# VectorE's mask of an adjacency tile moved behind the z pass, in a graph-attention and expert kernel

## The chip, the cores and the metric

The kernel runs on one core of a Trainium2 chip. Times are device microseconds (us) of one launch; lower is better. Engines are named as in the profile: PE (TensorE matmul), DVE (VectorE), ACT (ScalarE), POOL (GpSimd), SP (SyncE, which here only issues transfers).

## The reference

The graph-attention half, which is all that the change touches, for N = 2048 nodes and width 256:

```python
s1 = Wh1 @ a_w; s2 = Wh2 @ a_w
e = s1[:, None] + s2[None, :] + a_b
e = where(e >= 0, e, 0.2 * e)              # leaky relu
e = where(adj > 0, e, -9e15)               # mask by the adjacency matrix
att = softmax(e, axis=1)
x = x + att @ (h @ fc_w + fc_b)            # h = layernorm(x)
```

Behind it come a layer norm and a mixture of eight experts (top 2 of them per row).

## The kernel before

The 2048 rows of the attention matrix are worked in 16 tiles of 128 rows x 2048 columns. The five engines run their own programs side by side and wait for each other on semaphores; the order within an engine is the order in which the code is written. For tile u:

- SP loads adjacency tile u into one of two buffers `adj_sb[u % 2]`, once the z pass of tile u-2 has read that buffer.
- DVE `mask(u)` (L866) turns it in place into 0 or -9e15 (128x2048, one SBUF input).
- DVE `spread_s2(u)`, the **z pass** (L876), adds the row `s2_rows` to it, writes `z` and its row maximum (two SBUF inputs, 128x2048).
- ACT `relu_row(u)` and `relu(u, half)` (L540, L546) make `relu_part`, the part above zero, in two halves of 1024 columns.
- POOL `leaky(u)` computes two 128x1 values (`e_max` L427, `neg_max` L430), then adds `relu_part` to `z`: columns 0 to 1023 (**first addition**, 128x1024) and 1024 to 1535 (**second addition**, 128x512), both L435. DVE `leaky_rest(u)` (L896) adds the last 512 columns.
- ACT `exponent(u, half)` (L558) makes `probs`; its second half waits for POOL's second addition and for `leaky_rest(u)`.
- PE `turn(u, q)` (L1258) transposes `probs` in four quarters into PSUM banks; ACT `round_turned(u, q)` (L520) copies each out as `pt_hi` (the last as `pt_full`); DVE `rest_turned(u, q)` (L881) makes the remainder `pt_lo` for q = 0, 1, 2; PE `attend(u, q)` (L1277, L1272) multiplies with the value rows.
- DVE `finish_rows(u)` (L887, L889) divides by the row sums and adds to x; `statistics(u)` (L830) begins the next layer norm.

The function `attention(t, ...)` is one round of each engine. DVE's round t holds work on several tiles: `leaky_rest(t+1)`, `rest_turned(t, 2)`, `finish_rows(t-1)`, `mask(t+3)`, `statistics(t-1)`, `rest_turned(t+1, 0)`, z pass of t+3, `rest_turned(t+1, 1)`. ACT's round t is `exponent(t+1, 0)`, `round_turned(t, 2)`, `relu_row(t+2)`, `relu(t+2, 0)`, `round_turned(t, 3)`, `exponent(t+1, 1)`, `round_turned(t+1, 0)`, `relu(t+2, 1)`, `round_turned(t+1, 1)`. PE's round t is `attend(t, q)` and `turn(t+1, q)` for q = 0 to 3. Rounds 2 to 11 are a hardware loop on DVE, ACT and PE; the others are written out.

The z pass of t+3 may overwrite `z` only once `exponent(t+1, 1)` has read it; `masked(t+3)` holds the waits for that and for the mask.

Of the kernel before, what the change touches and what calls it, by code (L numbers as in the profile page):

```python
# [32 lines left out]
def graph_attention_experts(nc, x, adj, gnn_w, a_w, a_b, fc_w, fc_b, gate_w, gate_b, w1, b1, w2, b2, out):  # L33
    N, D = x.shape
    E, _, FF = w1.shape
    T = N // P
    DB = D // P
# [30 lines left out]
    with ctx:  # L68
# [723 lines left out]
        def _(vec):  # L792
# [36 lines left out]
            def statistics(t):  # L829
                vec.bn_stats(stats[:, bass.ds(t, 1), :], x_sb[:, bass.ds(t, 1), :]).then_inc(ln_step, 1)  # L830
# [32 lines left out]
            def mask(t, par, turn):  # L863

                vec.wait_ge(adj_in[par], 16 * turn + 16)
                vec.tensor_scalar(adj_sb[:, par, :], adj_sb[:, par, :], 0.0, MASKED, ALU.is_le, ALU.mult)\  # L866
                    .then_inc(mask_ready, 1)

            def masked(t):
                vec.wait_ge(mask_ready, t + 1)  # L870
                if not isinstance(t, int) or t > 1:
                    vec.wait_ge(probs_ready, 2 * t - 2)

            def spread_s2(t, par):

                vec.tensor_tensor_reduce(z[:, par, :], adj_sb[:, par, :], s2_rows[:, :], 1.0, -3.0e38,  # L876
                                         ALU.add, ALU.max, z_max[:, par:par + 1]).then_inc(z_ready, 1)

            def rest_turned(t, q):
                vec.wait_ge(pt_hi_ready, FULL_Q * t + q + 1)  # L880
                vec.tensor_tensor(pt_lo[:, q, :], turn_bank[q][:, :], pt_hi[:, q, :].bitcast(F32), ALU.subtract)\  # L881
                    .then_inc(pt_lo_ready, 1)

            def finish_rows(t, par):

                vec.wait_ge(attn_psum, t + 1)
                vec.reciprocal(row_rcp[:, bass.ds(t, 1)], attn_bank[par][:, D:D + 1]).then_inc(rcp_ready, 1)  # L887
                vec.wait_ge(rcp_ready, t + 1)
                vec.scalar_tensor_tensor(x_sb[:, bass.ds(t, 1), :], attn_bank[par][:, 0:D].unsqueeze(1),  # L889
                                         row_rcp[:, bass.ds(t, 1)], x_sb[:, bass.ds(t, 1), :],  # L890
                                         ALU.mult, ALU.add).then_inc(x1_ready, 1)

            def leaky_rest(t, par):

                vec.wait_ge(relu_ready, 3 * t + 3)
                vec.tensor_tensor(z[:, par, POOL_COLS:N], z[:, par, POOL_COLS:N], relu_part[:, POOL_COLS:N], ALU.add)\  # L896
                    .then_inc(e_rest_ready, 1)

            def attention(t, par, half):
                static = isinstance(t, int)  # L900
                here = not static or t >= 0
                following = not static or t + 1 < T
                ahead = not static or t + 3 < T
                if following and (not static or t > 0):
                    leaky_rest(t + 1, 1 - par)
                if here:
                    rest_turned(t, 2)
                if not static or t > 0:
                    finish_rows(t - 1, 1 - par)
                if ahead:  # L910
                    mask(t + 3, 1 - par, half + (3 + par) // 2)
                    masked(t + 3)
                if not static or t > 0:
                    vec.wait_ge(x1_ready, t)
                    statistics(t - 1)
                if following:
                    rest_turned(t + 1, 0)
                if ahead:
                    spread_s2(t + 3, 1 - par)
                if following:  # L920
                    rest_turned(t + 1, 1)

            def rest_value(t):

                vec.wait_ge(v_hi_ready, t + 1)
                vec.tensor_scalar(s1_pos[:, t:t + 1], value_bank[t % 4][:, D:D + 1], ab_col[:, :], 1 - SLOPE,
                                  ALU.add, ALU.mult).then_inc(s1_ready, 1)
                if t < SPLIT_T:
                    vec.tensor_tensor(v_lo[:, t, 0:D], value_bank[t % 4][:, 0:D], v_hi[:, t, 0:D].bitcast(F32),
                                      ALU.subtract).then_inc(v_ready, 1)  # L930
# [19 lines left out]
            leaky_rest(1, 1)  # L950
            masked(2)
            spread_s2(2, 0)
            rest_value(12)
            rest_turned(0, 0)
            rest_value(13)
# [2 lines left out]
                rest_value(t)  # L958
            for t in range(0, 2):
                attention(t, t % 2, t // 2)  # L960
            with vec.Fori(1, T // 2 - 2) as k:
                for par in range(2):
                    attention(2 * k + par, par, k)
            for t in range(T - 4, T - 1):
                attention(t, t % 2, t // 2)

            row_moments(1, EARLY_ROWS)
# [516 lines left out]
```

## Time and profile before

| what | us |
|---|---|
| median of 3 runs (497.81 to 498.07) | 497.96 |
| the profiled execution, its own time | 497.49 |
| its span, first to last instruction | 495.7 |
| busy in the span: PE / DVE / ACT / POOL | 464.6 / 377.4 / 315.9 / 226.7 |
| start of the z pass of tile 3, of tile 15 | 59.31, 161.95 |

The profiled execution is 0.47 us below the median; 1.8 us of its time lie outside the span. The attention rounds lie between about 54 and 185 us, the experts behind 235 us. Busy time is an average over stages; a matmul's busy time is modelled and overlaps the next, so a busy PE is not PE at its peak.

### The profile page before, as it was taken

What the parts mean: (1) busy time and instruction counts of PE and PEld (TensorE: products, weight loads), DVE (VectorE), ACT (ScalarE), POOL (GpSimd) and SP (SyncE); (2) the same over time, 40 slices, a digit from 0 to 9 for tenths busy, and PEclk for the clock granted to TensorE, in tenths of its full rate; (3) what the DMA queues carried; (4) which work ended last, traced back from release to release, by engine and by line L of the source; (5) the groups of instructions that cost most, each with busy time, mean ns of one, the idle gap of its engine ahead of it and who ended that gap; (6) DMA issues with size and microseconds to landing.
All of it is one profiled execution on the core that took longest, in us unless ns stands there. A gap on an engine that the chain in (4) does not pass through costs nothing.

```text
span 495.7 us, 10859 instructions
## 1 busy us (share of the span) xinstructions
PE 464.6 (94%) x3569; PEld 435.8 (88%) x3569; DVE 377.4 (76%) x640; ACT 315.9 (64%) x550; POOL 226.7 (46%) x235
## 2 busy tenths in 40 slices
PE   7599999999999999986999999999999999999992
PEld 7587899888989994976999999999999999999981
DVE  5978799999999763893697878787877777556670
ACT  1566887776868754102676666666666666679980
POOL 2308475554646400086325555555555544456312
PEclk9989999999999999998999999999999999999996
DMA  7406354454539009972112222222222222231000
GB/s 252 168 21 234 129 202 181 169 212 140 241 132 333 2 1 301 350 241 64 44 12 44 43 42 42 42 34 41 43 38 41 39 34 29 38 42 35 15 5 0
DMA packets 28402, 50.52 MB, mean 102 GB/s; under 512 B 3619, under 2 KB 23029, under 8 KB 26325
## 3 DMA queue, kind: packets, MB, share of 16 engines
q1 hardware_dynamic: 20884, 40.83, 23.6%
q0 software_dynamic: 7488, 9.32, 11.6%
q8 instruction: 16, 0.26, 0.2%
q14 instruction: 14, 0.11, 0.1%
HBM read 41.74 MB, written 9.31 MB: 103 GB/s over the span
## 4 chain that ended last, share of the span: by engine, by line
PE 49%; DMA 1%; DVE 1%; issue 1%; ACT 0%; POOLq 0%; POOL 0%; DVEq 0%; ACTq 0%
PE bank L1434 22%; PE bank L1396 18%; PE bank L1413 5%; PE bank L1379 2%; PE bank L1439 2%; DMA out<-y_sb,add_now 1%; DMA x_rows<-xn_dram,gather_now 1%; POOLq L68 0%; DVE h_lo L1139 0%; DVE w_lo L1114 0%; DVE w_lo L1094 0%; DVE h_hi L1137 0%; ACT w_hi L520 0%; POOL x_rows L469 0%; ACT y_sb L736 0%
## 5 line engine op out<-in xcount | busy, mean ns | idle before, releaser
L485 POOL DMA_INDIRECT out<-y_sb,add_now x39 | 71.4, 1832 | 108.2 <-ACT y_sb L736 91.3
L726 ACT ACTIVATE h_full<-bank,b_cols 128x256 f32<-128x256 f32 (+1 forms) x184 | 69.6, 445 | 50.4 <-DVE h_lo L1139 48.3
L520 ACT ACTIVATE w_hi<-w_sb 128x1024 fp32r x76 | 78.1, 1059 | 14.9 <-PE bank L1396 13.0
L1434 PE MATMUL bank<-w_hi,h_hi 128*128 128x256 f32 x304 | 86.6, 285 | 0.9 <-DVE w_lo L1114 0.9
L1434 PE MATMUL bank<-w_lo,h_hi 128*128 128x256 f32 x304 | 86.0, 283 | 0.0
L1434 PE MATMUL bank<-w_hi,h_lo 128*128 128x256 f32 x304 | 85.9, 283 | 0.0
L1396 PE MATMUL bank<-xt_hi,w_hi 128*128 128x256 f32 x256 | 74.4, 291 | 0.0
L435 POOL TENSOR_TENSOR z<-z,relu_part 128x1024 f32<-128x1024 f32 (+1 forms) x32 | 67.6, 2114 | 13.3 <-ACT relu_part L546 13.3
L1396 PE MATMUL bank<-xt_hi,w_lo 128*128 128x256 f32 x256 | 72.9, 285 | 0.0
L1396 PE MATMUL bank<-xt_lo,w_hi 128*128 128x256 f32 x256 | 72.8, 285 | 0.0
L1114 DVE TENSOR_TENSOR w_lo<-w_sb,w_hi 128x1024 fp32r<-128x1024 f32 x44 | 52.0, 1223 | 23.0 <-ACT w_hi L520 22.9
L1277 PE MATMUL bank<-v_hi,pt_hi 128*128 128x258 f32 x192 | 58.4, 304 | 5.6 <-DVE pt_lo L881 4.7
L1434 PEld LDWEIGHTS bank<-w_hi,h_hi 128*128 128x128 f32 x304 | 58.3, 192 | 1.1 <-issue 1.1
L1434 PEld LDWEIGHTS bank<-w_lo,h_hi 128*128 128x128 f32 x304 | 58.3, 192 | 0.0
L1434 PEld LDWEIGHTS bank<-w_hi,h_lo 128*128 128x128 f32 x304 | 58.3, 192 | 0.0
L1137 DVE CAST h_hi<-h_full 128x512 fp32r<-128x512 f32 x78 | 34.5, 442 | 29.9 <-PE bank L1434 26.1
L1139 DVE TENSOR_TENSOR h_lo<-h_full,h_hi 128x512 fp32r<-128x512 f32 x78 | 54.4, 697 | 2.7
L1277 PE MATMUL bank<-v_hi,pt_lo 128*128 128x258 f32 x192 | 54.3, 283 | 0.0
L1277 PE MATMUL bank<-v_lo,pt_hi 128*128 128x258 f32 x192 | 53.9, 281 | 0.0
L469 POOL DMA_INDIRECT x_rows<-xn_dram,gather_now x39 | 42.6, 1092 | 24.1 <-issue 14.5
L1396 PEld LDWEIGHTS bank<-xt_hi,w_hi 128*128 128x128 f32 x256 | 49.7, 194 | 0.2 <-ACT h_full L726 0.2
L1396 PEld LDWEIGHTS bank<-xt_lo,w_hi 128*128 128x128 f32 x256 | 49.6, 194 | 0.0
(205 smaller groups left out, 1076.8 us busy)
## 6 DMA issues: line engine op xcount, KB each, us to landing
adj_sb<-adj SPq DMA_DIRECT2D x16, 1024.0 KB, 4.8
w_sb<-L_ffn_W SPq DMA_DIRECT2D x16, 512.0 KB, 5.6
w_sb<-L_ffn_W SPq DMA_DIRECT2D x8, 1024.0 KB, 12.2
x_sb<-x SPq DMA_DIRECT2D x4, 512.0 KB, 5.8
out<-x_sb SPq DMA_DIRECT2D x4, 512.0 KB, 6.1
xn_dram<-xn SPq DMA_DIRECT2D x4, 512.0 KB, 5.3
x_rows<-xn_dram,gather_now POOLq DMA_INDIRECT x39, 2.9
out<-y_sb,add_now POOLq DMA_INDIRECT x39, 3.9
```

What stands on the lines that cost most here:

```text
L435: pool.tensor_tensor(z[:, par, cols], z[:, par, cols], relu_part[:, cols], ALU.add)\
L469: pool.indirect_dma_start(out=x_rows[:, par, h, :], out_offset=None, in_=xn2_dram, in_offset=bass.IndirectOffsetOnAxis(ap=gather_now[:, pa ...
L485: pool.indirect_dma_start(out=out, out_offset=bass.IndirectOffsetOnAxis(ap=add_now[:, par, h:h + 1], axis=0), in_=y_sb[:, par, h, :], in_o ...
L520: return act.activation(dst, src, ACT.Copy)
L726: act.activation(h_full[:, b % 2, i * n:(i + 1) * n], h_bank[k][:, i * n:(i + 1) * n], ACT.Relu, bias=b1_cols[:, bass.ds(e * FB + m * b + ...
L1114: vec.tensor_tensor(lo[:, rows, :].unsqueeze(1), w2_sb[:, bass.ds(e, 1), rows, :], hi[:, rows, :].bitcast(F32).unsqueeze(1), ALU.subtract) ...
L1137: vec.tensor_copy(hi, full).then_inc(h_hi_ready, 1)
L1139: vec.tensor_tensor(h_lo[:, blocks, cols], full, hi.bitcast(F32), ALU.subtract)\
L1277: mm = pe.matmul(attn_bank[par][:, 0:DX], left[:, q, cols], right[:, block_j, :], start=(block_j == 0 and n == 0), stop=False)
L1396: mm = pe.matmul(h_bank[b][:, i * TILE:(i + 1) * TILE], left[:, d, cols], right[:, par, d, :], start=(n == 0), stop=(n == len(passes) - 1))
L1413: mm = pe.matmul(h_bank[k][:, i * P:(i + 1) * P], w1_full[:, d, cols], xt_full[:, par, d, 0:P], start=(d == 0), stop=(d == DB - 1))
L1434: mm = pe.matmul(y[:, 0:D], left[:, fb, rows], right[:, fb, :], start=(fb == 0 and right is hi and left is h_hi), stop=False)
```

## The change

`mask` leaves the place behind `finish_rows` in round t, where it prepared tile t+3 for the z pass of the same round. It now stands right behind the z pass and prepares tile t+4, for the z pass of the next round. Tile 3's mask goes to the stage ahead of the rounds, behind the z pass of tile 2. The waits in `masked(t+3)` move from ahead of `statistics` to ahead of the z pass. DVE's hardware loop over rounds 2 to 11 is written out; the loops of the other engines stay.

```diff
                 if not static or t > 0:
                     finish_rows(t - 1, 1 - par)
-                if ahead:
-                    mask(t + 3, 1 - par, half + (3 + par) // 2)
-                    masked(t + 3)
-                if not static or t > 0:
                     vec.wait_ge(x1_ready, t)
                     statistics(t - 1)
                 if following:
                     rest_turned(t + 1, 0)
                 if ahead:
+                    masked(t + 3)
                     spread_s2(t + 3, 1 - par)
+                if not static or t + 4 < T:
+                    mask(t + 4, par, half + 2)
                 if following:
                     rest_turned(t + 1, 1)
...
             masked(2)
             spread_s2(2, 0)
+            mask(3, 1, 1)
             rest_value(12)
...
-            with vec.Fori(1, T // 2 - 2) as k:
-                for par in range(2):
-                    attention(2 * k + par, par, k)
-            for t in range(T - 4, T - 1):
+            for t in range(2, T - 1):
                 attention(t, t % 2, t // 2)
```

DVE's order in one written-out round before (round 1): `rest_turned(1, 1)`, `leaky_rest(2)`, `rest_turned(1, 2)`, the two rows of `finish_rows(0)`, mask of tile 4, `statistics(0)`, `rest_turned(2, 0)`, z pass of tile 4 (two instructions), `rest_turned(2, 1)`.

```order
L881 TENSOR_TENSOR pt_lo<-bank,pt_hi 128x512
L896 TENSOR_TENSOR z<-z,relu_part 128x512
L881 TENSOR_TENSOR pt_lo<-bank,pt_hi 128x512
L887 RECIPROCAL row_rcp<-bank 128x1
L889 SCALAR_TENSOR_TENSOR x_sb<-bank,row_rcp,x_sb 128x256
L866 TENSOR_SCALAR adj_sb<-adj_sb 128x2048
L830 BN_STATS stats<-x_sb 128x6
L881 TENSOR_TENSOR pt_lo<-bank,pt_hi 128x512
L876 ISA z,z_max<-adj_sb,s_rows 128x2048
L876 ISA z_max 128x1
L881 TENSOR_TENSOR pt_lo<-bank,pt_hi 128x512
```

DVE's order at the same place of the changed kernel, from the z pass of tile 3 on (the end of round 0, then round 1).

```order
L876 ISA z,z_max<-adj_sb,s_rows 128x2048
L876 ISA z_max 128x1
L866 TENSOR_SCALAR adj_sb<-adj_sb 128x2048
L881 TENSOR_TENSOR pt_lo<-bank,pt_hi 128x512
L896 TENSOR_TENSOR z<-z,relu_part 128x512
L881 TENSOR_TENSOR pt_lo<-bank,pt_hi 128x512
L887 RECIPROCAL row_rcp<-bank 128x1
L889 SCALAR_TENSOR_TENSOR x_sb<-bank,row_rcp,x_sb 128x256
L830 BN_STATS stats<-x_sb 128x6
L881 TENSOR_TENSOR pt_lo<-bank,pt_hi 128x512
L876 ISA z,z_max<-adj_sb,s_rows 128x2048
L876 ISA z_max 128x1
```

The mask (L866) has moved from behind L889 to behind the z pass, so that `rest_turned(t+1, 1)` and `leaky_rest(t+2)` (L896) now come behind it.

The second place is the stage ahead of the rounds. DVE there before, from the z pass of tile 2 to the last `s_pos` (the values s1 of each tile, which ACT and PE wait for).

```order
L876 ISA z,z_max<-adj_sb,s_rows 128x2048
L876 ISA z_max 128x1
L926 TENSOR_SCALAR s_pos<-bank,ab_col 128x1
L881 TENSOR_TENSOR pt_lo<-bank,pt_hi 128x512
L926 TENSOR_SCALAR s_pos<-bank,ab_col 128x1
L881 TENSOR_TENSOR pt_lo<-bank,pt_hi 128x512
L926 TENSOR_SCALAR s_pos<-bank,ab_col 128x1 x2
```

And the same place of the changed kernel.

```order
L876 ISA z,z_max<-adj_sb,s_rows 128x2048
L876 ISA z_max 128x1
L866 TENSOR_SCALAR adj_sb<-adj_sb 128x2048
L925 TENSOR_SCALAR s_pos<-bank,ab_col 128x1
L881 TENSOR_TENSOR pt_lo<-bank,pt_hi 128x512
L925 TENSOR_SCALAR s_pos<-bank,ab_col 128x1
L881 TENSOR_TENSOR pt_lo<-bank,pt_hi 128x512
L925 TENSOR_SCALAR s_pos<-bank,ab_col 128x1 x2
```

The mask of tile 3 now stands ahead of the last four `s_pos` values.

## Rows read from the trace of the kernel before

**Rows 1.** Stretch 96 to 156: length, busy of PE, PEld, DVE, ACT, POOL, clock, DMA.
```profile
96.00:156.00 60.00, 56.56 (x423) 52.94 (x421) 56.78 (x73) 44.72 (x63) 32.69 (x28) 1.00 0.54 198
```

**Rows 2.** DVE, written-out round 12: start, duration, line, operation.
```profile
156.56 0.68 DVE L896 TENSOR_TENSOR z<-z,relu_part 128x512 f32<-128x512 f32 x1
...
157.96 0.48 DVE L889 SCALAR_TENSOR_TENSOR x_sb<-bank,row_rcp,x_sb 128x256 f32<-128x256 f32 x1
158.36 2.62 DVE L866 TENSOR_SCALAR adj_sb<-adj_sb 128x2048 f32<-128x2048 f32 x1
161.01 0.43 DVE L830 BATCH_NORM_STATS2 stats<-x_sb 128x6 f32<-128x256 f32 x1
161.36 0.67 DVE L881 TENSOR_TENSOR pt_lo<-bank,pt_hi 128x512 fp32r<-128x512 f32 x1
161.95 2.32 DVE L876 CUSTOM_DVE_ANT_0 z<-adj_sb,s_rows 128x2048 f32<-128x2048 f32 x1
...
164.20 0.68 DVE L881 TENSOR_TENSOR pt_lo<-bank,pt_hi 128x512 fp32r<-128x512 f32 x1
164.80 0.68 DVE L896 TENSOR_TENSOR z<-z,relu_part 128x512 f32<-128x512 f32 x1
```

**Rows 3.** ACT beside it, relu_row of tile 14 to its second relu.
```profile
156.07 0.29 ACT L540 ACTIVATE relu_max<-z_max,s_pos 128x1 f32<-128x1 f32 x1 [2.08 <-DVE z_max L876]
156.28 1.14 ACT L546 ACTIVATE relu_part<-z,s_pos 128x1024 f32<-128x1024 f32 x1
...
157.79 1.14 ACT L558 ACTIVATE probs<-z,neg_max 128x1024 f32<-128x1024 f32 x1
158.83 0.58 ACT L520 ACTIVATE pt_hi<-bank 128x512 fp32r<-128x512 f32 x1
159.31 1.14 ACT L546 ACTIVATE relu_part<-z,s_pos 128x1024 f32<-128x1024 f32 x1
```

**Rows 4.** POOL, first addition of tile 14, second addition of tile 15.
```profile
157.49 2.40 POOL L435 TENSOR_TENSOR z<-z,relu_part 128x1024 f32<-128x1024 f32 x1 [0.20 <-ACT relu_part L546]
...
168.77 1.28 POOL L435 TENSOR_TENSOR z<-z,relu_part 128x512 f32<-128x512 f32 x1 [0.65 <-ACT relu_part L546]
```

**Rows 5.** DVE, earlier: operations that met additions of POOL, and a mask that met none.
```profile
43.28 1.22 DVE L866 TENSOR_SCALAR adj_sb<-adj_sb 128x2048 f32<-128x2048 f32 x1
...
47.91 0.69 DVE L896 TENSOR_TENSOR z<-z,relu_part 128x512 f32<-128x512 f32 x1 [0.49 <-ACT relu_part L546]
48.52 3.37 DVE L876 CUSTOM_DVE_ANT_0 z<-adj_sb,s_rows 128x2048 f32<-128x2048 f32 x1
...
59.31 2.29 DVE L876 CUSTOM_DVE_ANT_0 z<-adj_sb,s_rows 128x2048 f32<-128x2048 f32 x1
...
62.14 1.17 DVE L896 TENSOR_TENSOR z<-z,relu_part 128x512 f32<-128x512 f32 x1
```

**Rows 6.** POOL at the same times.
```profile
47.95 1.79 POOL L435 TENSOR_TENSOR z<-z,relu_part 128x512 f32<-128x512 f32 x1 [1.08 <-ACT relu_part L546]
...
59.69 3.07 POOL L435 TENSOR_TENSOR z<-z,relu_part 128x512 f32<-128x512 f32 x1 [0.23 <-ACT relu_part L546]
62.71 0.65 POOL L427 TENSOR_TENSOR e_max<-z_max,relu_max 128x1 f32<-128x1 f32 x1
63.43 0.19 POOL L430 TENSOR_TENSOR neg_max<-e_max,minus_one 128x1 f32<-128x1 f32 x1
63.58 2.41 POOL L435 TENSOR_TENSOR z<-z,relu_part 128x1024 f32<-128x1024 f32 x1
```

**Rows 7.** ACT, the first exponent of the rounds.
```profile
53.71 1.15 ACT L558 ACTIVATE probs<-z,neg_max 128x1024 f32<-128x1024 f32 x1 [0.28 <-DVE s_pos L926]
```

**Rows 8.** PE, first matmul of attend(14, 0) and of attend(15, 0).
```profile
170.88 0.37 PE L1277 MATMUL bank<-v_hi,pt_hi 128*128 128x258 f32 x1
...
178.71 0.37 PE L1277 MATMUL bank<-v_hi,pt_hi 128*128 128x258 f32 x1
```

**Rows 9.** The page's line on adjacency transfers: count, KB each, median us to landing.
```profile
adj_sb<-adj SPq DMA_DIRECT2D x16, 1024.0 KB, 4.8
```

## The prediction

> **What bounds the kernel now.** I read the stretches first, then the order of time of DVE, ACT and POOL in one round, then the places in the trace where DVE and POOL met. In the loop rounds DVE and PE are both nearly full [rows 1], so the round has to be walked. DVE's round 12 [rows 2] has no hole, from `leaky_rest` at 156.56 to the next at 164.80: 8.24 us. One operation is out of size in it: the mask takes 2.62, against 1.22 for the same shape at 43.28 [rows 5]. It starts at 158.36, while POOL's first addition runs from 157.49 for 2.40, to 159.89 [rows 4]; 1.22 before the mask's end at 160.98 is 159.76, so it did its work once POOL let go. The ring that sets the round is therefore z pass, `relu_row`, first half of `relu` [rows 3], POOL's first addition, mask, `statistics`, `rest_turned`, z pass. From the z pass of tile 3 (59.31) to that of tile 15 (161.95) there are 12 such rounds, 102.64 us, 8.55 each [rows 5, 2]; the loop rounds are longer than the written-out one. PE alone would need less: when DVE has no more masks, its rounds are 178.71 - 170.88 = 7.83 apart [rows 8].
>
> **Who blocks whom.** This is what the change hangs on. Three kinds of DVE operation meet POOL's additions in the trace, and one waits for the other whole:
> - z pass: 3.37 at 48.52 against 2.29 at 59.31; the first met the addition that ended at 47.95 + 1.79 = 49.74 [rows 5, 6].
> - `leaky_rest`: 1.17 at 62.14 against 0.68 [rows 5, 2]; it ended at 63.31, and 0.68 before that is 62.63, 0.13 before the recorded end of the addition (59.69 + 3.07 = 62.76).
> - That addition itself took 3.07 instead of 1.28 [rows 6, 4], since it came 0.38 behind a z pass: it worked only from 61.48, 0.12 before the z pass's recorded end.
>
> So whoever comes first keeps the other out, and the way is free some 0.13 before the recorded end. One more row decides: at 47.95 the addition was waiting behind a `leaky_rest` (47.91), and the z pass came right behind that at 48.52. The addition went first and the z pass waited. Back-to-back operations of DVE do not keep POOL out; who has waited longer goes next.
>
> The Trainium skill states this lock too ("SBUF — State Buffer", section "Who interferes with whom"): a DVE operation with two SBUF inputs, or in a 2-port mode, and a GpSimd operation that reads SBUF exclude each other for the whole instruction, whichever issues first. [...]
>
> **The change, part by part.**
>
> Mask, at its new place: straight behind the z pass, where POOL has at most a second addition waiting. Its own time is 1.22, and the next operation issues about 0.08 earlier, as behind the others (z pass 2.32, next at +2.25): 1.14. Its tile is requested when the z pass of two tiles before has ended, a whole round (8.24) earlier, and lands in 4.8 [rows 9]: no wait. Left out of the front of the round, it makes DVE's bare round 1.40 (`leaky_rest` to x1) + 0.51 (x1 0.48, and 0.03 as an estimate for the wait of `statistics` on it) + 0.35 + 0.59 + 2.25 + 1.14 + 0.60 = 6.84 [rows 2], below PE's 7.83. If nothing blocked, PE would set the round.
>
> What is now late is `leaky_rest(t+2)`. Before, it came 0.60 behind the z pass, ahead of POOL's first addition of tile t+3, which starts at 157.49, 1.53 behind the end of a z pass (155.96 = 156.56 - 0.60) [rows 2, 4]. Now the mask lies between. Call M the time at which DVE issues the next operation after the mask. `rest_turned` takes 0.60, so `leaky_rest` asks at M+0.60. POOL's `e_max` and `neg_max` wait for the mask; how fast they follow shows behind the `leaky_rest` of 62.14: DVE's next issue is 63.23, `neg_max` 63.43, addition 63.58 [rows 5, 6], that is M+0.35. The addition goes first, by 0.25 us, and `leaky_rest` waits for all of it. Queued behind `leaky_rest` on DVE are `rest_turned(t+1, 2)`, for which PE waits, and all of the next round; ACT's second exponent waits for it too, and PE's `turn` for that.
>
> The walk from M:
> - first addition M+0.35, lets go at +2.40-0.13 = M+2.62;
> - `leaky_rest`, `rest_turned`, reciprocal 1.40: M+4.02; x1 0.51, `statistics` 0.35: M+4.88;
> - meanwhile `leaky_rest` lands at M+3.30, exponent from 3.35, next issue 1.04 later [rows 3] at 4.39, `round_turned` done at 4.97. So `rest_turned(.., 0)` starts at M+5.02 and the z pass at M+5.61;
> - ACT's second relu starts at 4.87, ends at 6.01, and POOL's second addition asks at M+6.09, 0.48 behind the z pass, as it did at 59.69. It waits for the z pass (5.61 + 2.32 - 0.13 = M+7.80) and goes next, ahead of the mask that DVE issues only then;
> - it lets go 1.15 later, M+8.95; mask 1.14: the next M is at +10.09.
>
> So the round locks itself at 10.09: one wait of the old round (the mask's 1.40) is gone, two new ones (`leaky_rest` 2.02, mask 1.15) are there. It starts in round 0, since z pass and second addition there both hang on the same ACT copy, 0.4 apart. 12 rounds: 12 x 10.09 - 102.64 = **+18.4**. The loop written out is in this: all durations are those of written-out rounds, 0.3 shorter than the mean.
>
> Stage ahead of the rounds: tile 3's mask now delays the last `s_pos`, for which ACT waits at 53.71 [rows 7]; PE's first `attend` waits for the same. No addition runs then (the last ended at 49.74): **+1.1**. Its old place in round 0 gives nothing back, since DVE waited for ACT there.
>
> Tail: behind the last z pass (tile 15) there is no mask, `leaky_rest` comes 0.60 behind it and goes ahead of the addition. But PE is later there. In the locked round `attend(t+1, 2)` can start only when the `rest_turned` behind `leaky_rest` is done: M+3.22+0.73 = 3.95. Half a PE round, two attends and two turns, is about 4.0 (estimate from 7.83), so the next tile's `attend` starts at M+7.95, z+2.3; the following one 7.83 later at z+10.2. Before it was 170.88 - 161.95 = z+8.9 [rows 8, 2]. **+1.2**.
>
> Sum: 497.49 + 18.4 + 1.1 + 1.2 = **518.2**, against the profiled execution, which is 0.47 below the median. Nothing later absorbs it; the experts start from the attention's result.
>
> Bounds. A lead of 0.25 us for POOL is the least sure thing. If `e_max` and `neg_max` take 0.2 longer but still go first, each round grows by that: +2.4. PE idles 2.3 of 10.1 in these rounds; in [rows 1] its clock is 1.00, and no row has such rounds; a lower clock would lengthen PE's pieces on the path: up to +2 more. Upper end 523.
>
> **Rivals.**
> 1. *`leaky_rest` goes free* (DVE gets in ahead of the addition, or the mask ahead of the waiting second addition, which moves `e_max` behind it and opens the way). Then PE sets the round: 12 x 7.83 - 102.64 = -8.7, +1.1 ahead of the rounds, and about +1 at the tail, where PE rather than DVE is behind: 491. For it: 6.84 < 7.83, and a lead of only 0.25. Against: 48.52, where POOL went first. It decides from M+0.35 rising past M+0.60. Chance 0.16.
> 2. *Every other round escapes*: half of both, about 505. Against: the locked round leaves the same order behind that it began with. Chance 0.08.
> 3. *No change*: waits that add up to the old one's 1.4; 497 to 499. Nothing in the walk gives that. Chance 0.04.
> The forecast holds 0.72. A measurement of this kernel tells about 0.2% from no change. Faster 0.17, same 0.03, slower 0.80. The range goes from 503, which takes in most of the second rival, to 523.
>
> **What would show it.** Masks near 2.3 (1.22 + 1.15), `leaky_rest` near 2.7 in rounds 1 to 12, z pass 2.3, second additions near 2.9, first additions 2.4, z passes 10.1 apart, PE waiting for `pt_lo` and `probs` about 2 us a round, first exponent near 54.8. I am wrong if `leaky_rest` stays at 0.7: then masks are 1.2 and PE's rounds 7.8.

## The result, and the profile after

The changed kernel took 519.5 us (median of 4 runs, 517.92 to 519.86) against 497.88 before; ratio 1.0433, 95% interval 1.0416 to 1.0449. It is slower by 21.6 us; the forecast was 518.2, or 20.7 more than the profiled execution before. The profiled execution after is the lowest of the four, 517.92, with a span of 516.2.

DVE in the profile after, in order of time: the z pass of tile 3, then one round in which both new waits stand (a locked round, as the prediction calls it) from the z pass of tile 10 to that of tile 11, then the z pass of tile 15 and what follows it. Columns are start, duration, line, operation; some line numbers are up to three lower than before.

```profile
59.05 2.28 DVE L876 CUSTOM_DVE_ANT_0 z<-adj_sb,s_rows 128x2048 f32<-128x2048 f32 x1
...
119.91 2.28 DVE L876 CUSTOM_DVE_ANT_0 z<-adj_sb,s_rows 128x2048 f32<-128x2048 f32 x1
...
122.12 2.30 DVE L866 TENSOR_SCALAR adj_sb<-adj_sb 128x2048 f32<-128x2048 f32 x1
124.34 0.68 DVE L881 TENSOR_TENSOR pt_lo<-bank,pt_hi 128x512 fp32r<-128x512 f32 x1
124.94 2.67 DVE L896 TENSOR_TENSOR z<-z,relu_part 128x512 f32<-128x512 f32 x1
127.53 0.68 DVE L881 TENSOR_TENSOR pt_lo<-bank,pt_hi 128x512 fp32r<-128x512 f32 x1
...
128.84 0.43 DVE L830 BATCH_NORM_STATS2 stats<-x_sb 128x6 f32<-128x256 f32 x1
129.45 0.69 DVE L881 TENSOR_TENSOR pt_lo<-bank,pt_hi 128x512 fp32r<-128x512 f32 x1 [0.18 <-ACT pt_hi L520]
130.06 2.28 DVE L876 CUSTOM_DVE_ANT_0 z<-adj_sb,s_rows 128x2048 f32<-128x2048 f32 x1
...
180.75 2.28 DVE L876 CUSTOM_DVE_ANT_0 z<-adj_sb,s_rows 128x2048 f32<-128x2048 f32 x1
...
183.56 1.18 DVE L896 TENSOR_TENSOR z<-z,relu_part 128x512 f32<-128x512 f32 x1
```

POOL in the same round: second addition of tile 9, the two 128x1 values and the first addition of tile 10, then its second addition.

```profile
120.39 2.95 POOL L435 TENSOR_TENSOR z<-z,relu_part 128x512 f32<-128x512 f32 x1 [3.48 <-ACT relu_part L546]
123.29 1.18 POOL L427 TENSOR_TENSOR e_max<-z_max,relu_max 128x1 f32<-128x1 f32 x1
124.55 0.19 POOL L430 TENSOR_TENSOR neg_max<-e_max,minus_one 128x1 f32<-128x1 f32 x1
124.69 2.37 POOL L435 TENSOR_TENSOR z<-z,relu_part 128x1024 f32<-128x1024 f32 x1
130.53 2.95 POOL L435 TENSOR_TENSOR z<-z,relu_part 128x512 f32<-128x512 f32 x1 [3.47 <-ACT relu_part L546]
```

The two lists read as a dialogue. The mask (122.12) is held up by the second addition, which had asked at 120.39 and waited for the z pass: 2.30 instead of 1.22. When the mask lets go, `e_max`, `neg_max` and the first addition follow; the addition starts at 124.69, `leaky_rest` asks at 124.94, 0.25 later, and takes 2.67 instead of 0.68. In [rows 2] the mask was the only DVE operation that was held up for long.

What stands behind `leaky_rest` shows in ACT's order of time (its second exponent) and in the waits between 62 and 182 us (columns: engine and line, what it waited for, us in total, times, longest). In the two of the twelve rounds that the first line leaves out, the wait is put down to an addition of POOL.

```profile
127.78 1.15 ACT L558 ACTIVATE probs<-z,neg_max 128x1024 f32<-128x1024 f32 x1 [3.63 <-DVE z L896]
```

```profile
ACT probs L558 <- DVE z L896: 36.4, 10, 3.6
PEld bank L1274 <- DVE pt_lo L881: 27.2, 24, 1.3
PE bank L1274 <- DVE pt_lo L881: 21.5, 24, 1.1
```

PE waits twice a round for `pt_lo`, 21.5 us in all. The stretch that answers to [rows 1] shows it as well: PE 49.14 busy of 60 instead of 56.56, at a clock of 1.00, the 2.4 GHz level, as before.

```profile
96.00:156.00 60.00, 49.14 (x355) 44.63 (x354) 58.46 (x61) 39.01 (x54) 38.70 (x25) 1.00 0.41 151
```

Where the time went, from the two profiled executions: the 12 rounds from the z pass of tile 3 to that of tile 15 take 180.75 - 59.05 = 121.70 instead of 102.64, +19.06. `attend(14, 0)` starts at 190.95, 10.20 behind the last z pass instead of 8.93, +1.27. Ahead of them, the z passes of tiles 2 and 3 are 59.05 - 47.29 = 11.76 apart instead of 10.79, +0.97. Against that, the z pass of tile 2, ahead of the first operation that was moved, starts 1.23 earlier than before (47.29 against 48.52); between 24 and 30 us the clock was 1.00 there and 0.73 before. So `attend(14, 0)` is later by 20.07 in all, and the span ends later by 20.5.

### The profile page after: what moved, and what is told of

Read it like the earlier page. It is cut to its first block, busy times and chain, and to the rows that moved or that the text cites. A ratio compares the mean times of both kernels' runs of the same rounds, so it can differ in the third digit from the quotient of the medians.

```text
span 516.2 us, 10753 instructions
## 1 busy us (share of the span) xinstructions
PE 467.5 (91%) x3569; PEld 435.7 (84%) x3569; DVE 398.2 (77%) x640; ACT 317.4 (61%) x550; POOL 248.4 (48%) x235
## 4 chain that ended last, share of the span: by engine, by line
PE 47%; DMA 1%; DVE 1%; issue 1%; ACT 0%; POOLq 0%; POOL 0%; DVEq 0%; ACTq 0%
PE bank L1431 21%; PE bank L1393 17%; PE bank L1410 5%; PE bank L1376 2%; PE bank L1436 2%; DMA out<-y_sb,add_now 1%; DMA x_rows<-xn_dram,gather_now 1%; POOLq L68 0%; DVE h_lo L1136 0%; DVE w_lo L1111 0%; DVE w_lo L1091 0%; DVE h_hi L1134 0%; ACT w_hi L520 0%; POOL x_rows L469 0%; ACT y_sb L736 0%
## 5 line engine op out<-in xcount | busy, mean ns | idle before, releaser
L435 POOL TENSOR_TENSOR z<-z,relu_part 128x1024 f32<-128x1024 f32 (+1 forms) x32 | 82.9, 2593 | 44.5 <-ACT relu_part L546 44.5
L558 ACT ACTIVATE probs<-z,neg_max 128x1024 f32<-128x1024 f32 x32 | 36.7, 1147 | 45.0 <-DVE z L896 36.4
L1274 PEld LDWEIGHTS bank<-v_hi,pt_hi 128*128 128x128 f32 x192 | 36.3, 189 | 29.3 <-DVE pt_lo L881 27.2
L469 POOL DMA_INDIRECT x_rows<-xn_dram,gather_now x39 | 44.2, 1133 | 24.0 <-issue 14.4
```

The lines of the kernel that those rows point to most:

```text
L435: pool.tensor_tensor(z[:, par, cols], z[:, par, cols], relu_part[:, cols], ALU.add)\
L469: pool.indirect_dma_start(out=x_rows[:, par, h, :], out_offset=None, in_=xn2_dram, in_offset=bass.IndirectOffsetOnAxis(ap=gather_now[:, pa ...
L558: act.activation(probs[:, par, cols], z[:, par, cols], ACT.Exp, bias=neg_max[:, par:par + 1])\
L1274: mm = pe.matmul(attn_bank[par][:, 0:DX], left[:, q, cols], right[:, block_j, :], start=(block_j == 0 and n == 0), stop=False)
```

## The experiments

Two theories and a rival stood against each other. **A**: the order in which DVE and POOL come to their shared way sets the round; `leaky_rest` loses to the first addition and the mask to the second. **B**: what costs is DVE's work, the mask, ahead of the `rest_turned` for which PE waits. **C**: the written-out loop is slow in itself. Runs 1 to 4 are compared with one median of the kernel before (497.38), runs 5 to 7 with another (497.05).

**1. The loop written out alone.** The kernel before with

```diff
-            with vec.Fori(1, T // 2 - 2) as k:
-                for par in range(2):
-                    attention(2 * k + par, par, k)
-            for t in range(T - 4, T - 1):
+            for t in range(2, T - 1):
                 attention(t, t % 2, t // 2)
```

> The kernel before, with DVE's loop over rounds 2 to 11 written out and nothing else changed. Theory A (the slow rounds come from the order in which DVE and POOL reach their shared way: leaky_rest behind POOL's first addition, the mask behind the second): faster than before, since written-out rounds take 8.24 against a mean of 8.55, 12 x 0.31 = 3.7 less, so about 494. Rival C (the written-out loop itself is slow): near 519.

Measured: 494.59, ratio 0.9943 (0.9922 to 0.9964). C falls: written out, the loop is faster. From tile 5 to tile 14 the z passes are 8.32 apart on the mean instead of 8.57. One such round of DVE (z pass, mask, z pass):

```profile
118.39 2.32 DVE L876 CUSTOM_DVE_ANT_0 z<-adj_sb,s_rows 128x2048 f32<-128x2048 f32 x1
...
123.06 2.69 DVE L866 TENSOR_SCALAR adj_sb<-adj_sb 128x2048 f32<-128x2048 f32 x1
...
126.73 2.31 DVE L876 CUSTOM_DVE_ANT_0 z<-adj_sb,s_rows 128x2048 f32<-128x2048 f32 x1
```

Part of what the loop cost goes into the mask: counted from the z pass, DVE reaches it 0.08 earlier (4.67 instead of 4.75) and POOL's addition ends no earlier (6.28 instead of 6.24), so the mask grows from 2.57 to 2.69.

**2. The new order in the hardware loop.** The changed kernel with

```diff
+                if ahead:
+                    masked(t + 3)
+                if not static or t > 0:
                     vec.wait_ge(x1_ready, t)
                     statistics(t - 1)
...
-                    masked(t + 3)
                     spread_s2(t + 3, 1 - par)
...
-            for t in range(2, T - 1):
+            with vec.Fori(1, T // 2 - 2) as k:
+                for par in range(2):
+                    attention(2 * k + par, par, k)
+            for t in range(T - 4, T - 1):
                 attention(t, t % 2, t // 2)
```

> The changed order of DVE's operations, but in the hardware loop as before; the waits for probs and mask stand ahead of statistics as before. Theory A: as slow as the change or a little slower, 519 to 524, the z passes about 10.2 apart, leaky_rest near 2.7. Rival C (the written-out loop): back to 498 or 499.

Measured: 519.04, ratio 1.0433 (1.0386 to 1.0479). The order alone makes the loss. z passes are 10.16 apart, as without the loop; that the loop's overhead is hidden under ACT's and POOL's waits is the likely reason, and not shown by itself.

**3. POOL's first addition waits for `leaky_rest`.** The changed kernel with

```diff
                     pool.wait_ge(relu_ready, 3 * t + 2 + half)
+                    if half == 0 and (not isinstance(t, int) or t > 1):
+                        pool.wait_ge(e_rest_ready, t)
```

> The changed kernel, with one wait more: POOL's first addition of tile u starts only when leaky_rest(u-1) is done. DVE's order and the mask's place stay. Theory A: leaky_rest goes back to 0.68, and a walk with the mask still behind the second addition gives rounds of about 8.0: 519.5 less 12 x 2.0 is about 495. Rival B (the mask stands ahead of the rest_turned for which PE waits, and that is what costs): no gain, 517 to 520, or slower for the added wait.

Measured: 495.01, ratio 0.9948 (0.9928 to 0.9968). An added wait takes 24.5 us off the changed kernel. DVE's order is that of the change, so B falls as the cause of the loss. DVE, z pass to z pass:

```profile
115.98 2.28 DVE L878 CUSTOM_DVE_ANT_0 z<-adj_sb,s_rows 128x2048 f32<-128x2048 f32 x1
...
118.19 2.30 DVE L868 TENSOR_SCALAR adj_sb<-adj_sb 128x2048 f32<-128x2048 f32 x1
...
121.00 0.67 DVE L898 TENSOR_TENSOR z<-z,relu_part 128x512 f32<-128x512 f32 x1
...
124.13 2.28 DVE L878 CUSTOM_DVE_ANT_0 z<-adj_sb,s_rows 128x2048 f32<-128x2048 f32 x1
```

`leaky_rest` (L898 here) is back at 0.67; the mask is still held up by the second addition (2.30), and the round is 8.15, 0.15 over the expectation. What the mask ahead of `rest_turned` could still cost is the 0.33 a round that separates this from the 7.82 of the next two swaps.

**4. Almost no mask.** The changed kernel with

```diff
-                vec.tensor_scalar(adj_sb[:, par, :], adj_sb[:, par, :], 0.0, MASKED, ALU.is_le, ALU.mult)\
+                vec.tensor_scalar(adj_sb[:, par, 0:256], adj_sb[:, par, 0:256], 0.0, MASKED, ALU.is_le, ALU.mult)\
```

> The changed kernel with the mask on 256 of the 2048 columns; the other columns of the adjacency matrix go into the z pass unmasked, so this leaves out most of the mask. It takes about 0.95 of DVE's work out of each round, all of it ahead of rest_turned. Theory A: the lock stays, since the mask still waits for the second addition and leaky_rest for the first; only the 0.95 goes: 519.5 less 12 x 0.95 less 1.0 ahead of the rounds is 507, still slower than before, leaky_rest still near 2.7. Rival B: with almost no mask ahead of rest_turned the rounds fall to PE's 7.8: about 491.

Measured: 507.33, ratio 1.0188 (1.016 to 1.0216). With seven eighths of the mask gone the kernel is still 10 us slower than before, which only A had expected. DVE:

```profile
124.22 2.28 DVE L876 CUSTOM_DVE_ANT_0 z<-adj_sb,s_rows 128x2048 f32<-128x2048 f32 x1
...
126.42 1.37 DVE L866 TENSOR_SCALAR adj_sb<-adj_sb 128x256 f32<-128x256 f32 x1
...
128.31 2.68 DVE L896 TENSOR_TENSOR z<-z,relu_part 128x512 f32<-128x512 f32 x1
...
133.44 2.28 DVE L876 CUSTOM_DVE_ANT_0 z<-adj_sb,s_rows 128x2048 f32<-128x2048 f32 x1
```

A mask of 256 columns lasts 1.37, to 127.79, since the second addition runs to 127.64 (124.69 + 2.95), and `leaky_rest` still takes 2.68. The round is 9.22, 0.93 less than locked with the whole mask.

**5. Two neighbours swapped.** The changed kernel with

```diff
-                if not static or t + 4 < T:
-                    mask(t + 4, par, half + 2)
                 if following:
                     rest_turned(t + 1, 1)
+                if not static or t + 4 < T:
+                    mask(t + 4, par, half + 2)
```

> The changed kernel with two neighbouring operations of DVE swapped: rest_turned(t+1, 1) stands between the z pass and the mask, not behind the mask. The same operations, waits and loop. Theory A: leaky_rest now follows the mask at once, 0.35 ahead of POOL's first addition, and goes free (0.68); the mask may wait for the second addition for about 0.5 (mask near 1.7); PE sets rounds of 7.8: 519.5 less 12 x 2.3 less about 1 at the tail is 491. If the lead of 0.35 does not hold, leaky_rest stays near 2.7 and the time near 519.

Measured: 492.37, ratio 0.9896 (0.9874 to 0.9917). 27 us less than the change, by the place of one operation of 0.6 us. DVE, then POOL, in one round:

```profile
115.95 2.28 DVE L876 CUSTOM_DVE_ANT_0 z<-adj_sb,s_rows 128x2048 f32<-128x2048 f32 x1
...
118.76 1.69 DVE L866 TENSOR_SCALAR adj_sb<-adj_sb 128x2048 f32<-128x2048 f32 x1
120.37 0.68 DVE L896 TENSOR_TENSOR z<-z,relu_part 128x512 f32<-128x512 f32 x1
...
123.77 2.28 DVE L876 CUSTOM_DVE_ANT_0 z<-adj_sb,s_rows 128x2048 f32<-128x2048 f32 x1
```

```profile
119.33 1.17 POOL L427 TENSOR_TENSOR e_max<-z_max,relu_max 128x1 f32<-128x1 f32 x1
120.58 0.52 POOL L430 TENSOR_TENSOR neg_max<-e_max,minus_one 128x1 f32<-128x1 f32 x1
121.06 2.40 POOL L435 TENSOR_TENSOR z<-z,relu_part 128x1024 f32<-128x1024 f32 x1
```

`leaky_rest` now asks at 120.37, straight behind the mask, and it is `neg_max` that waits (0.52 instead of 0.19). The round is 7.82, PE's own (`attend` to `attend` it is 7.82 as well).

**6. `leaky_rest` ahead of the mask.** The changed kernel with

```diff
-                if following and (not static or t > 0):
-                    leaky_rest(t + 1, 1 - par)
                 if here:
                     rest_turned(t, 2)
...
-                if not static or t + 4 < T:
-                    mask(t + 4, par, half + 2)
                 if following:
                     rest_turned(t + 1, 1)
+                if not static or t + 2 < T:
+                    leaky_rest(t + 2, par)
+                if not static or t + 4 < T:
+                    mask(t + 4, par, half + 2)
```

> The changed kernel with leaky_rest(t+2) taken from the front of the next round to ahead of the mask: z pass, rest_turned(t+1, 1), leaky_rest(t+2), mask(t+4). Theory A: leaky_rest may wait for the second addition for about 0.5, the mask follows it ahead of the first addition and takes 1.2, the first addition waits for it instead, which nothing on the path needs: rounds of 7.8, about 491, as with the other swap.

Measured: 493.35, ratio 0.9919 (0.9895 to 0.9942). Same rounds, 7.82; here `leaky_rest` waits for the second addition (1.16) and the mask runs free (1.21).

```profile
124.40 1.16 DVE L896 TENSOR_TENSOR z<-z,relu_part 128x512 f32<-128x512 f32 x1
125.48 1.21 DVE L866 TENSOR_SCALAR adj_sb<-adj_sb 128x2048 f32<-128x2048 f32 x1
```

**7. Tile 3's mask back in round 0**, on top of the swap of run 5:

```diff
                     statistics(t - 1)
+                if static and t == 0:
+                    mask(3, 1, 1)
...
             spread_s2(2, 0)
-            mask(3, 1, 1)
             rest_value(12)
```

> The kernel with rest_turned(t+1, 1) ahead of the mask, and tile 3's mask back in round 0, where DVE waits for ACT, instead of ahead of the last s_pos values. Theory: 1.1 less than without this edit, since the first exponent no longer waits for that mask: about 490. If the mask ahead of the rounds was hidden, the same time as without it.

Measured: 489.32, ratio 0.9848 (0.983 to 0.9866), the fastest of all; 3.05 below run 5, where 1.1 was expected. The mask itself is worth 1.06: the z passes of tiles 2 and 3 are 10.70 apart instead of 11.76. The profiled executions show a second loss at this place, of TensorE's clock. In run 5 PE stood idle for 1.95 ahead of its first `attend`; this is its first matmul there:

```profile
55.04 0.55 PE L1274 MATMUL bank<-v_hi,pt_hi 128*128 128x258 f32 x1 [1.95 <-DVE pt_lo L881]
```

The stretches behind it (length; busy of PE, PEld, DVE, ACT, POOL; clock; DMA) show the 1.2 GHz level, 0.50, first alone and then mixed with the upper one:

```profile
55.04:58.00 2.96, 2.96 (x14) 2.96 (x15) 0.69 (x1) 2.96 (x5) 0.58 (x3) 0.50 0.89 365
...
58.00:62.00 4.00, 4.00 (x23) 4.00 (x22) 2.24 (x2) 2.92 (x5) 3.34 (x2) 0.60 0.00 0
```

In run 7 PE was idle for 0.88 there, and the clock stayed at 1.00, the 2.4 GHz level:

```profile
54.00:58.00 4.00, 4.00 (x37) 4.00 (x36) 2.52 (x4) 4.00 (x7) 3.04 (x3) 1.00 0.53 217
```

Run 5's first round, `attend(0, 0)` to `attend(1, 0)`, took 10.59, run 7's 7.81.

The other traces say the same, with one exception. Where tile 3's whole mask stands ahead of the rounds, PE is idle there for 1.93 (runs 2 and 3), 1.95 (run 6) and 1.98 (the change); the clock between 54 and 60 us is 0.73, 0.72, 0.72 and 1.00, and the first round takes 9.37, 9.34, 9.36 and 7.81. Where it does not stand there, or is short (before, runs 1 and 4), PE is idle for 0.89 to 1.00, the clock is 1.00 and the first round takes 7.79 to 7.80. So the clock fell in four of five executions with the longer idle time and in none of four with the shorter; why the profiled one of the change escaped stays open.

How the 3.05 between the medians divides is an estimate: 1.06 for the mask and 1.5 to 2.8 for the clock where it falls. The two profiled executions are 5.07 apart, and run 7's also reached the z pass of tile 2 earlier by 1.40, which is no part of the edit. The same edit on the changed kernel itself was not tried.

## Why the prediction was right, and where it was off

*The lock and who goes first*: shown. Run 3 takes away nothing but the meeting of `leaky_rest` with the first addition, and ends 24.5 us below the change. Runs 5 and 6 take it away by another order, which also puts a `rest_turned` ahead of the mask and shortens or ends the mask's wait, and end 26 to 27 us below. The lead of 0.25 that the prediction took from `e_max` and `neg_max` is what the profile after has, 124.69 against 124.94.

*The second addition ahead of the mask*: shown by the mask's 2.30 to 2.32 in all locked rounds, and by run 4, where a short mask waits for the same addition. That addition asks 0.48 behind the z pass (119.91 and 120.39), as forecast; the words "as it did at 59.69" are off, there it was 0.38, and nothing hangs on it.

*The size of the round*: 10.14 on the mean against 10.09 from the walk, 19.06 against 18.4. The term that was too small is the step from `leaky_rest` to ACT's exponent: the walk gave it 0.05, it takes 0.17 (124.94 + 2.67 = 127.61, exponent at 127.78). `rest_turned` and the z pass hang on that exponent: the z pass comes 5.72 behind M instead of 5.61, and the way from it to the next M takes 4.43 instead of 4.48.

*Ahead of the rounds*: +1.1 was forecast, and the z passes of tiles 2 and 3 moved apart by 0.97. The step that failed is what follows from it. The prediction priced a lower clock only as a bound for the locked rounds, where the clock stayed at 1.00, and put it at nothing here. In runs 2, 3, 5 and 6, which have the same mask at this place, PE's longer idle time was followed by the 1.2 GHz level, and the first round took 9.34 to 10.59 instead of 7.8: 1.5 to 2.8 more. The profiled execution of the change escaped it. It took 517.92 at a mean clock of 0.991; the other three took 519.47 to 519.86 at 0.979 to 0.981. That these lost their clock here fits the size, but they have no trace that shows where.

*The sum*: that 518.2 lies 0.3 from the profiled 517.92 is in part luck. From the z pass of tile 2 on, the three terms measure 0.97 + 19.06 + 1.27 = 21.30 against the forecast 20.7; the earlier start of that z pass takes 1.23 off, and 0.4 come on behind `attend(14, 0)`; no term of the sum holds either. By that earlier start the first exponent came at 53.54 and not near 54.8. The median of 519.5 is 1.3 above the forecast.

*The tail*: z+10.2 forecast, z+10.20 measured. But `leaky_rest` of tile 14 was to go free there and took 1.18 instead of 0.68 (183.56), since the second addition had waited through the last z pass; it cost nothing, as PE was later still.

*What PE waits for*: `pt_lo` alone, 1.8 us a round, not `probs` as well.

*The first rival's price*: 491. Runs 5 and 6 are that case, at 492.4 and 493.4, both with a slow clock in the profiled first round; the fastest execution of run 5 took 490.4. Run 7, with neither the mask's 1.1 ahead of the rounds nor that clock, has 489.3. The rival that every other round escapes does not occur: all locked rounds from tile 4 on are 10.06 to 10.17.

## What to carry to other kernels

Before an operation is moved off a blocked place, list every operation that meets the other engine's, and ask for each whether it now asks before or after its rival; a lead of a quarter of a microsecond decided 25 us here. A short operation that must pass the shared way, like `leaky_rest`, went free directly behind one that already held it (run 5), and cost the round nothing ahead of the point that starts the other engine (run 6). Where the order can't be changed, one more wait on the other engine can be a gain (run 3). And work put into a stage that feeds the matmul engine costs its own length and, where the engine's idle time grows, perhaps its clock as well, as in four of five traces here.

## What the runs showed of the hardware

- DVE and POOL in turns: a POOL operation that waits gets in between two DVE operations that follow each other at once (z pass and mask, 122.12; the mask takes 2.30 instead of 1.22), and DVE's `leaky_rest` gets in between two of POOL (run 5: `e_max`, then `leaky_rest`, then `neg_max`, 0.52 instead of 0.19). In both cases the engine that had waited went next. The Trainium skill puts it as "Issue order, not op shape, decides who blocks" ("SBUF — State Buffer", section "Who interferes with whom"); the trace agrees, with `leaky_rest` at 0.68 or 2.67 by an order of 0.25 us.
- A `tensor_tensor` with two SBUF inputs is held out until POOL's addition is over, 2.67 for 0.68, and so is the mask with one SBUF input, 2.30 for 1.22.
- TensorE's clock after idle time ahead of the first `attend`: 1.93 to 1.95 of idle was followed by the 1.2 GHz level in the traces of runs 2, 3, 5 and 6, in run 5 for 3 us or more; 1.98 in the changed kernel's profiled execution by none; 0.88 to 1.00 in the traces of before and of runs 1, 4 and 7 by none.
